# A recommender tower on one core: first group in halves, Gram blocks in four row tiles

**Profile.** How to read it: one execution, slowest core, us unless ns; L and a number is a source line. 1 busy time by engine, 2 the same in 40 slices (tenths; PEclk the granted TensorE clock), 3 DMA queues, 4 the chain that set the end, 5 groups by cost and what they waited for, 6 DMA issues and landing times.

```text
span 662.7 us, 9261 instructions
## 1 busy us (share of the span) xinstructions
PE 632.6 (95%) x2531; PEld 462.7 (70%) x2531; DVE 556.9 (84%) x1175; ACT 516.2 (78%) x1682; POOL 303.8 (46%) x277
## 2 busy tenths in 40 slices
PE   0599999999999999999999999999999999999998
PEld 0467777777777777777777777777777777776673
DVE  2478988889897979898898989797989889899780
ACT  3066878888888888887888888888888787889582
POOL 5765758574637263727455473726362320001400
PEclk9999999999999999999999999999999999999999
DMA  6651422323213232322222221323232210401000
GB/s 222 166 139 17 119 57 80 86 56 74 62 50 81 50 79 42 78 54 66 55 66 69 58 62 50 78 54 79 42 78 53 63 30 6 159 0 33 0 1 0
DMA packets 67625, 43.39 MB, mean 65 GB/s; under 512 B 48491, under 2 KB 51563, under 8 KB 67190
## 3 DMA queue, kind: packets, MB, share of 16 engines
q1 hardware_dynamic: 61218, 39.82, 22.1%
q0 software_dynamic: 5120, 1.29, 2.2%
q10 hardware_dynamic: 1236, 1.70, 0.8%
HBM read 39.44 MB, written 2.07 MB: 63 GB/s over the span
## 4 chain that ended last, share of the span: by engine, by line
PE 72%; DVE 21%; issue 2%; DMA 2%; POOL 1%; SPq 1%; DVEq 0%; ACT 0%
PE l L584 16%; PE l L585 15%; PE l L586 15%; PE l L538 14%; DVE cur L476 10%; DVE acc L504 6%; PE gm L547 3%; PE l L599 2%; DVE cur_lo L462 2%; DVE prod L504 1%; POOL looked L313 1%; DVE acc L501 1%; PE gm L623 1%; PE gm L620 1%; PE gm L621 1%
## 5 line engine op out<-in xcount | busy, mean ns | idle before, releaser
L398 ACT ACTIVATE prod<-l,e_tile 128x128 f32<-128x128 f32 x1536 | 460.8, 507 | 93.7 <-PE l L586 79.7
L584 PE MATMUL l<-w_lo,cur_hi 128*128 128x512 f32 (+1 forms) x640 | 304.4, 476 | 4.3 <-issue 1.4
L585 PE MATMUL l<-w_hi,cur_lo 128*128 128x512 f32 (+1 forms) x640 | 247.8, 387 | 0.0
L586 PE MATMUL l<-w_hi,cur_hi 128*128 128x512 f32 (+1 forms) x640 | 246.8, 386 | 0.0
L504 DVE SCALAR_TENSOR_TENSOR acc<-l,e_tile,acc 128x128 f32<-128x128 f32 x704 | 202.4, 342 | 49.6 <-PE l L586 47.5
L476 DVE TENSOR_REDUCE cur<-prod 128x64 f32<-128x1664 f32 x128 | 239.9, 1875 | 0.1
L217 POOL TENSOR_TENSOR rows<-rows 117x512 f32<-117x512 f32 x105 | 135.3, 1299 | 201.4 <-DMA rows<-scratch 200.4
L313 POOL DMA_INDIRECT looked<-table,idx x160 | 156.6, 978 | 38.6 <-issue 33.4
L584 PEld LDWEIGHTS l<-w_lo,cur_hi 128*128 128x128 f32 x640 | 120.2, 188 | 64.9 <-DVE acc L504 22.7
L585 PEld LDWEIGHTS l<-w_hi,cur_lo 128*128 128x128 f32 x640 | 120.6, 188 | 44.7 <-issue 25.3
L586 PEld LDWEIGHTS l<-w_hi,cur_hi 128*128 128x128 f32 x640 | 120.2, 188 | 24.1
(11 more groups left out here) (49 smaller groups left out, 191.9 us busy)
## 6 DMA issues: line engine op xcount, KB each, us to landing
rows<-scratch SPq DMA_DIRECT2D x128, 234.0 KB
looked<-table,idx POOLq DMA_INDIRECT x160, 2.4
rows<-f SPq DMA_DIRECT2D x1, 2496.0 KB, 9.4
e_block<-e_tile SPq DMA_DIRECT2D x128, 9.8 KB
gram<-f SPq DMA_DIRECT2D x1, 1280.0 KB, 9.8
gram<-f SPq DMA_DIRECT2D x1, 1216.0 KB, 12.5
scratch<-looked SPq DMA_DIRECT2D x16, 72.0 KB, 2.2
wt<-w_top ACTq DMA_DIRECT2D x1, 768.0 KB, 4.7
```

The costliest lines, as they stand in the source:

```text
L398: last = nc.scalar.activation(prod[:, par, :, r * FB + j], l2[k % RING][:, j * M:(j + 1) * M], ACT.Copy, scale=e_tile[:, i % 2, q, f:f + 1])
L584: nc.tensor.matmul(out, hi, w1_lo[:, cols], start=True, stop=False)
L585: nc.tensor.matmul(out, lo, w1_hi[:, cols], start=False, stop=False)
L586: nc.tensor.matmul(out, hi, w1_hi[:, cols], start=False, stop=True).then_inc(layer2_bank, 1)
```

**Old kernel.**

| | us |
|---|---|
| median of 3 runs (664.43 to 665.42) | 665.39 |
| profiled execution | 664.59 |
| span of the profiled execution | 662.7 |
| PE busy | 632.6 (95%) |
| DVE busy | 556.9 (84%) |
| ACT busy | 516.2 (78%) |
| POOL busy | 303.8 (46%) |
| mean granted TensorE clock | 1.0 of full speed |

**Reference program.**

```python
def _L0_rec_ref(inputs, f0, f1, f2):           # inputs: [512, 39, 16]
    x0 = inputs
    xk = inputs
    outs = []
    for W in [f0, f1, f2]:
        b, f, d = x0.shape
        g = xk.shape[1]
        z = jnp.einsum('bfd,bgd->bfgd', x0, xk).reshape(b, f * g, d)
        cur = jnp.einsum('bpd,pm->bmd', z, W)  # m: 128 maps
        outs.append(cur)
        xk = cur
    return jnp.sum(jnp.concatenate(outs, axis=1), axis=-1)
...
    e = jnp.stack([tbl_0[ids[:, 0]], ..., tbl_38[ids[:, 38]]], axis=1)
    z = _L0_rec_ref(e, L0_rec_f0, L0_rec_f1, L0_rec_f2)
    h = jnp.concatenate([z, dense_ctx], axis=1)
    h = jnp.maximum(h @ W_top1 + b_top1, 0.0)
    h = jnp.maximum(h @ W_top2 + b_top2, 0.0)
    y = h @ W_top3
```

**Modification.** Four things change together. (1) The first group is gathered, written, loaded and put through layer 1 in two halves of two tiles; the second half's products and layer 1 are done within tiles 0 and 1. Its shifted chunks are issued from two queues, and the second half of `f1` is loaded after the first half's rows were written. (2) The Gram blocks of a group's four tiles are made in one visit, after the first bank of the next group's second tile: each block is cut into four row tiles of 32 partitions and 2 samples, each row tile with a bank of its own out of the ring, which has 6 banks now. ScalarE copies the four banks in a row. (3) The sum of layer 1 over the width, `sum_cur1`, stands behind the next group's first bank. (4) The weights of the network on top are loaded later, by the SP queue.

```diff
-RING = 5
+RING = 6
+FIRST = 2
+FIRST_B = GB // FIRST
+FIRST_K = P // FIRST_B
+FIRST_Q = -(-F // FIRST_K)
+FIRST_T = GT // FIRST
+FIRST_ROW = ROW // FIRST
...
-LAYER1_AT = {(0, 4): 0, (0, 9): 1, (1, 3): 2, (1, 7): 3, (2, 1): 4, (2, 4): 5, (2, 8): 6}
+LAYER1_AT = {(0, 6): 0, (0, 9): 1, (1, 6): 2, (2, 3): 3, (2, 8): 4, (3, 1): 5, (3, 4): 6}
 E_TURN_AT = (0, 2)
-FIRST_LAYER1_AT = {(1, 6): 0, (1, 9): 1, (2, 2): 2, (2, 5): 3, (2, 8): 4, (3, 0): 5, (3, 2): 6}
-FIRST_E_TURN_AT = (1, 0)
+FIRST_LAYER1_AT = {(2, 6): 0, (2, 8): 1, (3, 0): 2, (3, 2): 3, (3, 3): 4, (3, 5): 5, (3, 6): 6}
+FIRST_E_TURN_AT = (2, 4)
+SECOND_HALF_AT = {(1, 2): range(0, 3), (1, 3): range(3, 5), (1, 4): range(5, NC1)}
+SECOND_HALF_E_TURN_AT = (1, 0)
+SECOND_HALF_PAIRS_AT = {(0, 2): range(0, 2), (0, 3): range(2, 4), (1, 0): range(4, NC1)}
+RT = 4
+KT = P // RT
+SB = TB // RT
+BATCHES = GT // RT
+CUR2 = GT + 1
+GRAM_AT = (1, 0)
...
+def ring_order():
+    for n in range(NT):
+        for b in range(NB):
+            yield "layer2", n, b
+            for i, k in batches_after(n // GT, n % GT, b):
+                for h in range(RT):
+                    yield "gram", i * BATCHES + k, h
...
-            write_rows(0)
-            load_fields(0)
+            write_first(0)
+            load_first_fields(0)
+            for c in range(1, NC1, 2):
+                load_first(sp, 0, c)
+            write_first(1)
+            load_first_fields(1)
             for c in range(NC1):
-                load_shifted(0, c)
-            load_block(0)
+                load_first(sp, 1, c)
...
-            for q in range(LQ):
-                gather(0, q)
+            for h in range(FIRST):
+                for q in range(FIRST_Q):
+                    gather_first(h, q)
...
+            for h in range(2):
+                cast_w1(h)
+            act.wait_ge(first_written[0], 16 * 3)
+            for c in range(0, NC1, 2):
+                load_first(act, 0, c)
+            load_w1(act, 1)
...
                 for r, b in enumerate(ACT_BANKS):
+                    if r == 0:
+                        for group, batch in batches_after(i, q, b - 1):
+                            for h in range(RT):
+                                copy_gram(group * BATCHES + batch, h)
...
-                    if b == GRAM_COPY and n >= GRAM_LAG:
-                        copy_gram(n - GRAM_LAG)
...
+                    if r == 0 and q == 0 and i > 0:
+                        sum_cur1(i)
                     if r < HALVES and n > 0:
                         reduce_products(n - 1, r)
-                    if r == 2 and q == GT - 1 and i + 1 < NG:
-                        if i == 0:
-                            split_lo(1)
-                        sum_cur1(i + 1)
+                    if r == 1 and q == GT - 1 and 0 < i < NG - 1 or r == 2 and q == GT - 1 and i == 0:
+                        split_lo(i + 1)
...
-                nc.tensor.matmul(gm[:, 0:TB * FG], cur2[:, n % 2, :],
-                                 e_block[:, i % 2, q, :, :].rearrange("p b f -> p (b f)"),
-                                 start=True, stop=True).then_inc(gram_done, 1)
+            def make_grams(batch):
+                i, k = divmod(batch, BATCHES)
+                pe.wait_ge(cur2_made, HALVES * RT * (batch + 1))
+                pe.wait_ge(block_in[i % 2], 16 * TB * (i // 2 + 1))
...
+                    for h in range(RT):
+                        bank_is_free(PLACE["gram", batch, h])
+                for t in range(RT):
+                    n = batch * RT + t
+                    for h in range(RT):
+                        at = slice(h * KT, (h + 1) * KT)
+                        nc.tensor.matmul(gram_bank(batch, h)[:, t * SB * FG:(t + 1) * SB * FG],
+                                         cur2[at, n % CUR2, :],
+                                         e_block[at, i % 2, n % GT, :, :].rearrange("p b f -> p (b f)"),
+                                         start=True, stop=True).then_inc(gram_done, 1)
```

More of the change, by code:

```diff
@@ L76, in fields, with batches_after @@
     return range(b * FB, min(F, (b + 1) * FB))
+def batches_after(i, q, b):
+    return [(i - 1, k) for k in range(BATCHES)] if i > 0 and (q, b) == GRAM_AT else []
+def ring_order():
[5 more added lines that the diff above has]
+                    yield "gram", i * BATCHES + k, h
+IN_RING = list(ring_order())
+PLACE = {x: k for k, x in enumerate(IN_RING)}
+TAIL = len(IN_RING)
 DVE_PER_TILE = sum(len(fields(b)) for b in DVE_BANKS)
@@ L149, in cin_tower, with ring @@
         l1 = ps("l1")
-        gm = ps("gm")
+        def ring(k):
+            return l2[k % RING]
         ids_in = sem("ids_in")
@@ L161, in cin_tower @@
         idx_made = sem("idx_made")
+        first_gathered = [sem(f"first_gathered_{h}") for h in range(FIRST)]
+        first_written = [sem(f"first_written_{h}") for h in range(FIRST)]
+        first_a_in = sem("first_a_in")
+        first_b_in = [sem(f"first_b_in_{c}") for c in range(NC1)]
         gathered = [sem(f"gathered_{r}") for r in range(LOOKED)]
@@ L250, in load_shifted @@
             def load_shifted(group, c):
-                wait(sp, layer1_chunks, (group - 1) * NC1 + c + 1)
+                sp.wait_ge(layer1_chunks, layer1_through(group - 1, c))
                 at = scratch.offset + (group * EXT + c * JC) * ROW
@@ L316, in gather, with make_pairs @@
                 ).then_inc(gathered[r], 16)
-            make_indices(slice(0, 1))
+            def make_pairs(group, c):
+                if c == 0:
+                    pool.wait_ge(a_in[group % 2], 16 * (group // 2 + 1))
+                pool.wait_ge(b_in[c], 16 * (group + 1))
+                nc.gpsimd.tensor_tensor(rows[0:KC, 2 + c, :], rows[0:KC, group % 2, :], rows[0:KC, 2 + c, :],
+                                        ALU.mult).then_inc(pairs_made, 1)
+            make_indices(slice(0, 1), NG)
             pool.wait_ge(idx_made, 1)
-            for q in range(LQ):
-                gather(0, q)
-            make_indices(slice(1, NG))
+            for h in range(FIRST):
+                for q in range(FIRST_Q):
+                    gather_first(h, q)
+            make_indices(slice(1, NG), NG + 1)
             pool.wait_ge(idx_made, 2)
@@ L325, in _ @@
                 gather(1, q)
-            for q in range(EARLY):
+            for q in range(LQ):
                 gather(2, q)
@@ L334, in _ @@
                     ahead = ahead[2:]
-                if i == 0:
-                    for q in range(EARLY, LQ):
-                        gather(2, q)
-            pool.wait_ge(layer1_chunks, NG * NC1)
+            pool.wait_ge(layer1_chunks, layer1_through(NG - 1, NC1 - 1))
             nc.gpsimd.memset(dense, 0.0).then_inc(dense_zero, 1)
@@ L369, in copy_hi @@
             def copy_hi(group):
[L370 removed]
+                act.wait_ge(layer1_chunks, layer1_through(group, NC1 - 1))
                 if group >= 2:
@@ L373, in copy_hi, with copy_gram @@
                 nc.scalar.copy(cur_hi[:, group % 2, :], l1[:, :]).then_inc(hi_made, 1)
-            def copy_gram(n):
-                act.wait_ge(gram_done, n + 1)
-                if n == 0:
+            def copy_gram(batch, h):
+                act.wait_ge(gram_done, grams_through(batch))
+                if batch == 0 and h == 0:
                     act.wait_ge(w1_lo_made, len(W1_PARTS))
                     act.wait_ge(ws_made, 1)
[L380 to L384, removed]
+                gram_copy(nc.scalar.copy, batch, h).then_inc(gram_copied, 1)
+            copy_first_e(0)
+            copy_first_hi(0)
+            for h in range(2, len(W1_PARTS)):
+                cast_w1(h)
             for n in range(NT):
@@ L411, in _ @@
                 nc.scalar.copy(w2_hi[:, cols], w2[:, cols]).then_inc(w2_hi_made, 1)
[L412 to L415, removed]
+            for h in range(0, RT, 2):
+                copy_gram(NG * BATCHES - 1, h)
+            act.wait_ge(gram_copied, NG * BATCHES * RT - RT // 2)
+            act.wait_ge(last_gram_copied, RT // 2)
             for f in range(PLAIN, F):
@@ L484, in _ @@
                 par = n % 2
-                if q == 0:
-                    dve.wait_ge(e_tile_made, i + 1)
+                if n == 0:
+                    dve.wait_ge(e_tile_made, 1)
+                if n == FIRST_T or n >= GT and q == 0:
+                    dve.wait_ge(e_tile_made, of_group(i))
                 done = 0
                 for r, b in enumerate(DVE_BANKS):
-                    k = n * NB + b
-                    dve.wait_ge(layer2_bank, k + 1)
+                    dve.wait_ge(layer2_bank, n * NB + b + 1)
+                    bank = ring(PLACE["layer2", n, b])
                     for j, f in enumerate(fields(b)):
@@ L526, in turn_e @@
                 pe.wait_ge(a_in[group % 2], 16 * (group // 2 + 1))
-                wait(pe, e_tile_made, group)
+                pe.wait_ge(e_tile_made, of_group(group - 1))
                 for t in range(GT):
@@ L531, in turn_e, with turn_first_e, first_layer1 @@
```

(38 more changed lines are left out.)

286 lines of the change are left out of this document (186 added, 100 removed).

**Effect.** New time over old: 0.9572, so faster.

The changed kernel takes 636.52 us (median of 6 runs, 635.17 to 637.82), the kernel before 665.05 us in 6 runs measured with them. The ratio is 0.9572, 95% interval 0.9555 to 0.9589: 28.5 us less. The profiled execution took 637.82 us, with a span of 636.0 us.

A forecast was written before the change was run, and what follows sets the result against it. TensorE was taken to set the pace between the start and the tail. 665.4 - 16 (15 groups) - 9 (start) + 1 (tail) = 641 us, stated as 643 us for possible ring stalls, range 631 to 656.

The forecast's parts named there:

- What sets the time: Middle of the run: TensorE sets the pace, busy all but 0.28 us of 100; 36.0 us a group, net 1.1 saved.
- Row tiles: Gram blocks: 2.16 us a group becomes about 0.7, gaining about 1.4 us, less 0.4 us for the visit itself.
- The moved sum: Layer 1's sum, moved away from the bank TensorE waits for, gives perhaps 0.1 us a group.
- Ring stalls: Stalls in the ring of banks, the likelier surprise: forecast set at 643 us instead of 641.
- The start: Before layer 2: halves save 6 us of gathers and about 4 us more, perhaps 1 us given back; net 9 us.
- The tail: End of the kernel: the last four blocks wait for the last sum, plus 1 us.
- The slow case: Gram passes run one after another, 32 times 0.12 us, plus 0.5 us stall: 689 us; chance of slower 0.05.

**Why the prediction was right, and where its steps missed.**

The forecast was 643 us (631 to 656), clearly faster; 636.52 us was measured, 28.5 us less than before instead of 22. The direction and the range held. The steps, one by one:

**What sets the time: half right.** The forecast read the middle of the run as bound by TensorE, busy all but 0.28 us of 100, and took 1.1 us off a group of 36.0. A group now takes 34.63 us, 1.30 less. But a busy TensorE isn't one at its full pace: in the kernel before, the chain of waits ran over VectorE for 8.5 us at each group's end (317.84 to 326.39 us in one of them), in all over 21% of the span. The row of the split at 320.01 us, which the forecast read, stands in this chain.

**Row tiles, 1.0 us a group forecast (1.4 less 0.4 for the visit).** Measured 0.90 us: with whole blocks in the same single visit a group took 35.53 us, and the kernel 651.84 us. The 32 passes start within 0.86 us; with 128 rows for each of them they need 3.4 us and the kernel 675.39 us. The forecast had the four run side by side at three quarters of the ideal. They run side by side fully (a set of four every 0.112 us, as long as a single pass with 128 rows), but such a set is dearer than 80 columns are in a long pass (0.27 x 80 / 320 = 0.07 us), so the eight sets take about 0.9 us and not 0.7. The Trainium skill, in "TensorE: Matmul & The Clock Gate", Part 3 on packing small matmuls, says that matmuls of 32 rows in different row groups run concurrently, and gives 3.07 times for four tiles of 512 columns. The trace agrees on the overlap: the starts within a set are 0.007 us apart, where the section has about 4 ns (0.004 us). Against whole blocks of 320 columns the gain here was smaller: 2.16 to about 0.9 us for the passes, 2.4 times, and 2.16 to 1.28 us for the visit, 1.7 times.

**The moved sum, 0.1 us a group forecast: wrong step.** Put back alone, the sum changed nothing (34.63 us a group, 637.06 us). What mattered was a part of the change that neither the list of the four changes nor the forecast names, though the diff shows it: layer 1's chunks of the next group reach into the fourth tile, where none stood before (the copy and the split of its result come one bank later with them). The new places alone, in the kernel before, took 0.40 us off a group (35.53 us; 658.20 us in all), and VectorE's share of the chain of waits fell from 21 to 3%. And without them the row tiles would have brought nearly nothing: with the new Gram visit but layer 1, copy, split and sum in their old places, a group took 35.84 us and the kernel 654.51 us. With copy and split left at their new places it was the same (35.86 us, 653.50 us in all), so moving these two without the chunks doesn't help. The forecast said that VectorE's 32.1 us of work a group left room down to 34 us. Over the group that is true, but not in its fourth tile, where TensorE ran through ten banks in 6.70 us and VectorE had 9.0 us of work, so TensorE was held up at the next group's second bank. **The main cause of the measured outcome** is therefore the pair: row tiles that take 0.90 us of Gram time out of TensorE's stream in each group, and an even spread of layer 1 over the four tiles (8.4 to 8.9 us each) which takes 0.40 us of waits for VectorE away and lets the 0.90 come through. 1.30 us over 15 groups are 20 us, 4 more than forecast.

**Ring stalls.** The forecast went from its sum, 641, to 643 us because it took stalls in the ring for the likelier surprise. They didn't come: the visit cost 1.28 us in all, 0.4 us more than its passes, and that had been counted. TensorE waited 1.6 us ahead of all 16 visits together.

**The start, 9 us forecast, all of it for the halves: near by number, wrong in its parts.** The second group began 7.5 us earlier in the profiled execution. Layer 2 began 11.1 us earlier, more than the 10 us of the forecast, and the first group then took 3.2 us longer, where 1 us had been allowed: it holds the second half's layer 1, and in this trace TensorE ran at half its clock from 24.6 to 31.4 us. With TensorE's wait ahead of that stretch filled, the clock stayed up there and the first group took 1.5 us less. With the first group whole the kernel took 642.23 us, so by the medians the halves are worth 5.7 us and not 9. Another 4.0 us were there without the halves (second group at 70.1 us instead of 74.0), from things that the forecast didn't name. One is that the offsets of the tables now travel with the indices, so the first gather starts at 3.67 us instead of 5.46. Another is that the two Gram blocks in the first group are gone, 1.1 us. So the sum was near by luck. It also varies: in five other traces of kernels whose start is the same or nearly so, the second group began at 64.3 to 66.5 us, in the changed kernel's at 66.6.

**The tail, 1 us forecast.** 0.7 us measured (54.4 to 55.1 us from the last bank to the end).

**The slow case, 689 us.** It assumed passes one after another at 0.12 us each. The price was right, 0.112 us with 128 rows, but the row tiles do overlap.

**What to carry to other kernels.**

Time taken out of the bounding engine's stream is only won if the second engine can follow at every place of the loop: compare both engines' time tile by tile, not their shares over the loop, and put the extra work of the one where the other has extra work too. Here the same saving was worth 0.09 or 0.90 us a group by where other matmuls stood. The chain of waits of the kernel before already tells: it named VectorE for 21% of a span in which TensorE was busy 95%. Cutting blocks with a short contraction into row tiles paid here (1.28 us against 2.16 for a visit), but each piece brings a weight load, so without the overlap the cut is a loss (3.58 us against 2.16).

**What the runs showed of the hardware.**

A pass of 80 columns with a new load of 128x128 weights before it takes 0.112 us of TensorE's stream, though a pass of 320 columns, also with a new load, takes 0.27 us, so that 80 of its columns come to 0.07 us. With 32 rows each, in turn over four row tiles, four such passes start 0.007 us apart, and the next four 0.112 us after them: four for the time of one.

On this one core the granted clock fell to half for 3.4 or 6.8 us once in some executions, at different places: in the changed kernel's trace at 24.6 us, in the one with whole Gram blocks at 25.7, in the one with the start's gap filled at 560, with the old places of layer 1, copy, split and sum at 577, with 128 rows in each Gram pass at 594 us, and in the five other traces not at all before their end. All five falls came behind waits of TensorE of 1.1 to 1.9 us (in the changed kernel 1.9 us up to 24.3 us, with the start's gap filled 1.54 us up to 558.5 us). But the five traces without a fall have such waits too, of 1.4 to 1.9 us, and between 556 and 560 us the changed kernel's TensorE was busy for 2.46 of 4 us with no fall behind it. The changed kernel's six runs had mean clocks from 0.995 to 1.000 and took 637.82 us at the lowest and 635.17 and 636.10 us at full clock. What decides it stays open.

An early start can also be lost again: in the run with only the sum of layer 1 put back layer 2's first bank came at 25.8 us, 2.3 us earlier than in the changed kernel, but the sixth bank then stood waiting and the second group began only 0.9 us earlier. The gaps there, 2.54 us ahead of the sixth bank and 2.04 ahead of the seventh instead of 0.68, stand where the kernel waits for the third part of the split weights and then for VectorE's products; that this is the bound of the start now was read from these gaps and wasn't tried.
